# Radial functions computed with edges on partitions and turned on TensorE, one-hots built by groups of three pairs

**Profile.** The page is one execution under the profiler, slowest core; times in us unless marked ns, Lnnn a source line. Parts: engine busy times, 40 slices in busy tenths (PEclk is TensorE's granted clock), DMA queues, the critical chain, the costliest instruction groups (busy, mean ns, idle before and its releaser), DMA issues.

```text
span 710.5 us, 12768 instructions
## 1 busy us (share of the span) xinstructions
PE 540.6 (76%) x4214; PEld 251.3 (35%) x4223; DVE 529.1 (74%) x1185; ACT 391.7 (55%) x712; POOL 386.3 (54%) x410
## 2 busy tenths in 40 slices
PE   4566675878787778788877687787888675589996
PEld 2322232433333333333333243333334253344442
DVE  6575588879889879978888898987878663354283
ACT  4254365766667766666766676666667253343200
POOL 8657666566666666666666666666664042025300
PEclk9557899899999999999999999999999897689999
DMA  8787789898997897897898888789896130000021
GB/s 239 257 251 225 221 234 275 252 255 221 274 270 226 261 270 226 255 245 256 243 259 251 250 249 253 222 240 256 255 335 199 58 106 1 0 1 0 2 90 56
DMA packets 57653, 142.81 MB, mean 201 GB/s; under 512 B 10354, under 2 KB 29470, under 8 KB 57578
## 3 DMA queue, kind: packets, MB, share of 16 engines
q0 software_dynamic: 25600, 104.02, 49.8%
q1 hardware_dynamic: 19866, 20.29, 9.3%
q10 hardware_dynamic: 12112, 17.57, 9.1%
HBM read 119.31 MB, written 12.33 MB: 185 GB/s over the span
## 4 chain that ended last, share of the span: by engine, by line
PE 45%; DVE 20%; issue 14%; ACT 7%; another core or an unknown queue 7%; DMA 3%; ACTq 1%; POOL 1%; DVEq 1%; POOLq 0%
PE psum L1407 9%; PE psum L1307 8%; PE psum L1301 6%; PE psum L1283 6%; DVE side L1026 5%; PE psum L1271 4%; ACT side L695 3%; PE psum L1292 3%; DVE side L1023 3%; ACT side L703 2%; DVE hot L1014 2%; PE psum L1376 2%; PE psum L1315 1%; DVE work L1026 1%
## 5 line engine op out<-in xcount | busy, mean ns | idle before, releaser
L562 POOL DMA_INDIRECT side<-node_table,src_c x234 | 234.0, 1000 | 130.0 <-remote 50.0
L695 ACT ACTIVATE side<-key_no,less_key 128x320 bf16<-128x320 f32 x314 | 159.1, 555 | 6.9 <-DVE less_key L989 2.0
L1307 PE MATMUL psum<-side,hot 128*32 128x128 f32 x1404 | 124.8, 288 | 30.8 <-issue 30.6
L1301 PE MATMUL psum<-side,hot 128*32 128x512 f32 x468 | 134.2, 640 | 1.5 <-issue 0.8
L703 ACT ACTIVATE side<-side,one_f 128x640 bf16<-128x640 bf16 x157 | 128.8, 820 | 10.5 <-remote 8.2
L1010 DVE TENSOR_TENSOR side<-node_no,slow_c 128x256 bf16<-128x256 f16 x157 | 66.3, 422 | 71.9 <-remote 62.7
L1283 PE MATMUL psum<-side 128*128 128x320 bf16 x314 | 73.5, 317 | 60.4 <-issue 48.2
L1026 DVE TENSOR_TENSOR side<-side,psum 128x768 f32<-128x768 f32 x117 | 110.6, 945 | 0.0
L562 POOL DMA_INDIRECT work<-node_table,src_c x80 | 80.5, 1006 | 54.7 <-issue 24.2
L1307 PEld LDWEIGHTS psum<-side,hot 128*32 128x32 f32 x1404 | 73.8, 113 | 59.0 <-issue 57.3
L1271 PE MATMUL psum<-w2s,radial 123*128 123x384 bf16 x314 | 83.4, 349 | 8.9 <-DVE work L1026 5.3
(11 more groups left out here) (192 smaller groups left out, 703.6 us busy)
## 6 DMA issues: line engine op xcount, KB each, us to landing
radial<-xw ACTq DMA_DIRECT2D x48, 180.0 KB
xw<-rc_rows SPq DMA_DIRECT2D x18, 360.0 KB
side<-node_table,src_c POOLq DMA_INDIRECT x234
sum_rows<-stage SPq DMA_DIRECT2D x208, 16.0 KB
sum_rows<-zeros_bf SPq DMA_DIRECT2D x1, 2688.0 KB, 11.4
node_table<-work ACTq DMA_DIRECT2D x8, 320.0 KB, 4.2
side<-sum_rows ACTq DMA_DIRECT2D x10, 256.0 KB, 4.6
xw<-in_x SPq DMA_DIRECT2D x1, 2304.0 KB
```

The source lines that it names most:

```text
L562: g.indirect_dma_start(out=rows[i % SLOT_PAIRS][:, j, :], out_offset=None, in_=node_table, in_offset=bass.IndirectOffsetOnAxis(ap=src_c[:, ...
L695: a.activation(key_off[:, b, j, :], key_no[:, :], ACT.Abs, bias=less_key[:, t:t + 1]).then_inc(L["key_off_made"], 1)
L1301: mm(bank[b][j * SPAN:(j + 1) * SPAN, :], hot[:, i % HOTS, j, 0, :], rows[s][:, j, 0:4 * C], start=first, stop=True, skip_group_check=True)
L1307: last = mm(bank[b][(2 + j) * SPAN:(3 + j) * SPAN, k * C:(k + 1) * C], hot[:, i % HOTS, j, 1 + k, :], rows[s][:, j, 4 * C:5 * C], start=fi ...
```

**Timings so far.**

- timed runs: median 647.41 us (645.03 to 652.15, 3 runs)
- span of the one profiled execution: 710.5 us
- busy of that span: PE 540.6, PEld 251.3, DVE 529.1, ACT 391.7, POOL 386.3 us
- instructions: PE 4214, PEld 4223, DVE 1185, ACT 712, POOL 410
- chain that ended last: PE 45%, DVE 20%, "issue" 14%, ACT 7%, unknown queue 7%, DMA 3%
- moved by DMA: 142.81 MB in 57653 packets

**Computes.**

```
x_j = x[src]; v_j = x_j[:, :384].reshape(E,128,3); s_j = silu(x_j[:, 384:] @ W1 + b1) @ W3 + b3
n   = 1 .. 20
rbf = sqrt(2/R_CUT) * sin(n*pi*r/R_CUT) / r                    # r: one distance per edge
cut = 0.5 * (cos(pi*r/R_CUT) + 1) * (r < R_CUT)
s1, s2, s3 = split(s_j * (rbf * cut @ W2 + b2))                # "basis": E x 384
msg = [v_j * s1 + s3 * edge_attr,  s2]
x   = x + segment_sum(msg, dst)
```

**Change tried.** Six things change, all ahead of or in the pass.

- **Radial functions.** `r` is turned on PE in the start to one edge a partition (`r_c`, 324 columns), and the cutoff factor is computed there (`coef_c`). No `rc_rows`, no broadcasts, no ones rows by DMA, no `load_stack`. A piece is now 40 tiles (20 pairs), 8 pieces: `cells` holds 84 words a tile. The six DVE instructions work on 128x40x20 elements, ACT has one sine and one copy. The three bf16 parts are the high halves of f32 words, read with a step of two.
- **Turning.** For each four tiles (`turn_stack`) PE multiplies eight 64-column windows of `cells` with a bf16 identity into PSUM, and ACT copies the 128x512 result to `stacks` as bf16 (`take_stack`), from which `basis` takes its weights. There are 79 such quads.
- **One-hots by group.** `receiver_hots` makes both receiver one-hots for a group of 6 tiles in two instructions, `sender_hots` the senders' in one. Its output has the tile number innermost (`src_hot[:, b, :, 0:T]`), compared with a precomputed `node_wide` and with `slow_c` broadcast over the middle axis.
- **Counts by group.** `count(n)` issues its matmuls for a whole group together, one group late, the last one after the last `combine`.
- **Shifts.** All `shift` matrices are made in one instruction in the start.
- **Places.** `take_sums` and `take_total` come earlier in ACT's order. Piece 0's angle, rounding and remainder stand before the last `table_vec`, the other three steps at the head of the pass. The load of `x` no longer waits for the last piece.

```diff
+            def turn_stack(q):
+                if q % PIECE_QUADS == 0:
+                    pe.wait_ge(L["low_made"], q // PIECE_QUADS + 1)
+                    pe.wait_ge(L["wave_copied"], q // PIECE_QUADS + 1)
+                if q:
+                    pe.wait_ge(L["stack_taken"], q)
+                for j in range(QUAD):
+                    for h in range(2):
+                        last = mm(bank[7][h * WINDOW:(h + 1) * WINDOW, j * P:(j + 1) * P], window(QUAD * q + j, h),
+                                  ident_bf[:, :], start=True, stop=True)
+                last.then_inc(L["stack_turned"], 1)
...
-                v.tensor_tensor(src_hot[:, h, :, :], node_no[:, :].unsqueeze(1).to_broadcast((P, 2, P)),
-                                slow_c[:, pair].unsqueeze(2).to_broadcast((P, 2, P)), ALU.is_equal
-                                ).then_inc(L["src_hot_made"], 1)
...
+            def sender_hots(n):
+                t, b = tiles_of(n), n % 2
+                T = t.stop - t.start
+                if n >= 2:
+                    dve.wait_ge(L["counted"], n - 1)
+                v.tensor_tensor(src_hot[:, b, :, 0:T], node_wide[:, :, 0:T],
+                                slow_c[:, t].unsqueeze(1).to_broadcast((P, P, T)), ALU.is_equal).then_inc(L["src_hot_made"], 1)
...
+            def take_stack(q):
+                act.wait_ge(L["stack_turned"], q + 1)
+                if q >= STACK_BUFS:
+                    act.wait_ge(L["basis_made"], 2 * (q - STACK_BUFS) + 2)
+                a.copy(stacks[:, q % STACK_BUFS].rearrange("p t e -> p (t e)"), bank[7]).then_inc(L["stack_taken"], 1)
...
-            sp.wait_ge(S["rc_made"], 1)
-            sp.dma_start(rc_rows[1].rearrange("(g f) -> g f", f=GE), coef).then_inc(S["coef_stored"], 16)
-            load_r(1)
-            sp.wait_ge(S["coef_stored"], 16)
-            load_coef(0)
...
                 for i in range(PAIRS):
-                    count(i)
                     pe.wait_ge(L["products_made"], 2 * i + 2)
                     if i + 2 < PAIRS:
                         basis(i + 2)
+                    if i % 2 == 0 and i // 2 + 2 < QUADS:
+                        turn_stack(i // 2 + 2)
                     add_up(i)
                     if i >= GP and i == GP * group_of(i) + 1:
                         combine(group_of(i) - 1)
+                    if i >= GP and i % GP == 0 and i // GP < LG:
+                        count(i // GP - 1)
                 combine(LG - 1)
+                count(LG - 1)
```

More of the change, by code:

```diff
@@ L69, in build @@
     EXTRA = -(-N // SPAN)
-    TABLE_STEPS = 9
+    TABLE_STEPS = 10
     FAR = 2.0 ** 20
@@ L297, in through, with piece_slots, after, piece_cells @@
             return (n + of - 1 - b) // of
-        def rc_piece(k, i):
-            piece = rc_rows[k, i * PG:(i + 1) * PG].rearrange("(c f) -> c f", c=CHUNKS)
-            return piece.unsqueeze(0).to_broadcast((N_RBF, CHUNKS, PC))
         def filter_bank(w):
             return bank[5 + w % FILTER_BANKS]
-        def piece_at(i):
-            return 0 if i == 1 else PIECE_PAIRS * (i - 1) - 8
-        def piece_pairs(step):
-            return {piece_at(i) + step: i for i in range(1, PIECES)}
-        def stores_past(pair):
-            return -(-(pair - 6) // GP)
+        def piece_slots(k):
+            return {[s for s in range(PIECE_PAIRS * (p - 1), PIECE_PAIRS * p) if s % GP][k]: p for p in range(1, PIECES)}
+        def after(slots):
+            return {s + 1: p for s, p in slots.items()}
+        def piece_cells(p, k, n=1):
+            return cells[:, p % 2, :, k * N_RBF:(k + n) * N_RBF]
+        def high_half(p, k):
+            halves = cells[:, p % 2].bitcast(BF16).rearrange("p t (e h) -> p t e h", h=2)
+            return halves[:, :, k * N_RBF:(k + 1) * N_RBF, 1]
         def more_passes(eng):
@@ L552, in _ @@
             g.tensor_copy(w2s[:, :], wb).then_inc(S["w2_made"], 1)
-            pool.wait_ge(S["lo_made"], 1)
-            for q in range(PARTS):
-                g.dma_start(radial[q * N_RBF:(q + 1) * N_RBF, 0:PG].rearrange("p (c f) -> p c f", c=CHUNKS),
-                            part[:, STACK[q], :]).then_inc(S["first_stack"], 16)
             split_bias(C3, 2 * C3, 10)
@@ L714, in take_total @@
                 a.copy(stage[:, n % STAGES, :], bank[4 + n % 2][:, 0:C]).then_inc(L["sums_taken"], 1)
-            sine_at, high_at, middle_at = piece_pairs(3), piece_pairs(5), piece_pairs(7)
-            stack_at = {piece_at(1) + 10 + q // 2: (1, (q, q + 1)) for q in range(0, PARTS, 2)}
-            for i in range(2, PIECES):
-                stack_at.update({piece_at(i) + 9 + q: (i, (q,)) for q in range(PARTS)})
+            sine_at, copy_at = after(piece_slots(2)), after(piece_slots(4))
             def key_pass(first):
+                if not first:
+                    sine(0)
+                    copy_wave(0)
+                for q in range(2):
+                    take_stack(q)
                 for i in range(PAIRS + 1):
@@ L975, in _ @@
             table_vec(8)
+            dve.wait_ge(S["pool_const"], 12)
+            angles(0)
+            near(0)
+            remainder(0)
             dve.wait_ge(S["base_spread"], 1)
@@ L1063, in message_pass @@
+            def message_pass(rows_in=None):
+                if rows_in is not None:
+                    angles(0)
+                    near(0)
+                    remainder(0)
+                scaled(0)
+                less_high(0)
+                low_part(0)
+                receiver_hots(0)
                 for i in range(PAIRS):
                     messages(i, rows_in)
-                    if rows_in is None:
-                        piece_steps(i)
-                    if i % GP == 0 and i // GP < LG:
-                        shifts(i // GP)
@@ L1069, in message_pass @@
-                    if i > GP and (i - 1) % GP == 0:
-                        add_counts((i - 1) // GP - 1)
-                for n in range((PAIRS - 2) // GP, LG):
-                    add_counts(n)
+                    n = i // GP
+                    if i % GP == 0 and n + 1 < LG:
+                        receiver_hots(n + 1)
+                    if i % GP == 1 and n < LG:
+                        sender_hots(n)
+                    if i % GP == 2 and n >= 1:
+                        add_counts(n - 1)
@@ L1074, in _ @@
+                    for step, slots in steps_at:
+                        if i in slots:
+                            step(slots[i])
+                add_counts(LG - 1)
             dve.wait_ge(S["uv_made"], 1)
@@ L1211, in _ @@
             pe.wait_ge(S["pool_const"], 2)
+            pe.wait_ge(S["ld_r"], 32)
+            for j in range(TJ):
+                last = turn_(bank[4][:, j * GR:(j + 1) * GR], r_r[:, j * P:(j + 1) * P], ident[0:GR, 0:GR])
+            last.then_inc(S["r_turned"], 1)
             pe.wait_ge(S["ld_s"], 32)
```

454 lines of the change are left out of this document (200 added, 254 removed).

**Effect.** New time over old: 0.962, so faster.

| | before | after |
|---|---|---|
| median of the timed runs beside each other, us | 647.11 | 622.35 (620.86 to 628.44) |
| ratio, with 95% interval | 1 | 0.962 (0.956 to 0.968) |
| repeated in a second comparison | 644.11 | 622.93, ratio 0.963 (0.956 to 0.970) |
| span of a profiled execution, us | 710.5, taken again: 647.1 | 619.0, taken again: 622.0 |

So 25 us less; 618 had been forecast. Where an execution took over 1.5% longer than the fastest of its kernel, the medians in this document leave it out. The span of the changed kernel's first profiled execution lies 1.9 us under that execution's timed value. The 63 us by which the first profiled execution of before stood above its timed runs are gone when it is profiled again.

The account below looks back on a forecast made before the run. DVE was taken to bound the timed pass (412 of 434 us), with POOL's 392 us of gathers next and longest after the change. 647.4 - 6 (start) - 27 (pass) + 3.5 (end) = 617.9, so 618 us; 8-in-10 range 598 to 645.

Parts of the forecast that it names:

- The sum: Whole kernel: 647.4 less 6 for the start, less 27 for the pass, plus 3.5 for the end, 617.9 us.
- The stall as the profile's own: Message pass: PE's stop in each group, 1.2 us a group or 63 us, belongs mostly to the profiled execution.
- The rival by which PE's records would slow the timed runs (719): Pass: PE instructions per group are limited in timed runs too, so the pass takes 508 us; chance 0.08.
- DVE bounds the timed pass, and POOL is 20 us behind it: Pass before the change: DVE's work 412 us of 434, POOL's gathers 314 x 1.25 = 392 us.
- The sign against it: Against the unchanged-pass rival: DVE hardly waits for a gather in the pass, and POOL waits for sums.
- The pass, -27: Message pass: falls from 434 to 407 us, with POOL's 392 us of gathers the longest sum.
- POOL does not bind: Pass: POOL sets no bound and DVE takes the fast rate; pass 385, result 596 us, chance 0.07.
- the gain is not there: Pass: timed runs already go by the gathers, so only start and end move; 645 us, chance 0.08.
- DVE's terms: Pass after: products 229, counts 21, one-hots 72 to 93, pieces 38; in all 360 to 381 us.
- PE as bound (0.15): Pass: turning and stepped weights cost more, PE 420 us, 433 with waits; result 645 us, chance 0.15.
- Start, -6: Before the pass: rc_rows store and read back, 11 us, vanish, DVE steps enter; -6 us, bounds -1 and -9.
- End, +3.5: After the pass: the last count stands behind the last combine; +3.5 us, bounds 0 and 5.

Follow-up runs that it names:

- the kernel with the reduction: Changed kernel with an extra DVE reduction of 576 elements (one SBUF input, 18 values written) in each group; 634.50 us, ratio 0.985.
- sender slow: Changed kernel with the senders' group one-hot written tile outermost, the sender's number broadcast innermost; 628.98 us, ratio 0.970.

**Why the prediction was right, point by point.**

**The sum was right, 618 against 622, and so was the bound of the changed kernel.** POOL sets the pass. Half the gathers give 26 us back, half the bytes nothing. The closeness of the numbers is partly luck. The gain of the pass was forecast 8 us too high, and the start and the end came out better than forecast by 1.5 us and by 1.5 to 5.5. And the 407 us forecast for the pass, against 411 from the first product's start (52.5) to the last one's end (463.4), had 11 us for waits on top of 396 at a steady 1.25. POOL's waits for sums were 8 us; the larger part was the 19 us of long gathers, which the sum didn't have.

**The stall as the profile's own: right.** The second profile has none of the 63 us. The rival by which PE's records would slow the timed runs (719) is out: there are 800 more matmuls in the pass and the result is faster.

**"DVE bounds the timed pass, and POOL is 20 us behind it": the step that failed.** DVE's 412 us were right (411 with half the gathers). POOL's term, 314 x 1.25 = 392, was mis-sized: the spacing came from one stretch without a long gather, and the mean over the pass was 426.7 / 313 = 1.36 before and 411.9 / 313 = 1.32 after. POOL stood at 427, over DVE. The sign against it was misread as well: "DVE hardly waits for a gather in the pass" rests on the earlier trace rows, which begin after the last gathers have landed, and "POOL waits for sums" on the profile with the stall. In the second profile DVE waits 14.4 us for gathers and POOL 7 us for sums.

**The pass, -27: measured -19.** Two errors. The pass before was taken as what is left of 647 less 60 and 153, 434 us; by the second profile it is 428 from first to last product, and the end is 159 from there. And the gain was taken as DVE's 434 coming down to POOL's 392 plus waits. In truth both came down. DVE's one-hots took its work from 412 to 368 us, and this was needed: with the one-hots small again DVE held the pass at 428. POOL came down from 427 to 412 us, because DVE holds its gathers less: 34 us of excess before, 19 after. Of the 34, 29.9 us belong to gathers that began in the shift and the three one-hots behind it, and 9.1 of the 19 to gathers in one-hots. That the larger and faster one-hots did this is not shown: with small ones at the group's place, the shift out of the pass and a wait between most of them, the excess was 12.4 us, but POOL waited for sums there. What the runs do show is that slower senders' one-hots bring some of it back (25 us).

**"POOL does not bind" (596) and "the gain is not there" (645):** neither came true, but each had a point. 596 is what the changed kernel does with half its gathers. The second said that the timed pass already went by the gathers, which was so. It missed that their cost depends on DVE.

**DVE's terms.** Receivers' one-hots 1.07 us a group against 0.93 (a wait between the two of them costs 0.1); senders' 0.47 against the low end 0.46; pieces as forecast. In all DVE is busy 368 us from first to last product against 360 to 381.

**PE.** A quad takes 0.35 us, the low bound, where I took 0.72. The low bound was for column halves that overlap; the rows show the time but not the overlap itself. The step of eight makes a load 147 ns instead of 99, 15 us in all, half of the 31 that I bounded it by. The count in one run of six is busy 1.05 us against 3 x 0.43 in the earlier trace rows, 12 us in all where I took 16. PE as bound (0.15) is excluded: 19 us more of it cost nothing.

**Start, -6: measured -7.5**, within the bounds; the first gather is 9 us sooner, but the first product waits 1.89 us for the basis, so it is the turned weights that are late there now. **End, +3.5: measured between -2 and +2.** L1061 does start 4.6 us further behind the last product's end than L1107 did (8.7 and 4.1), so the mechanism was as told. But the stage after it had waited 2.33 us before for the sums to be read back, so it starts only 2.3 us further behind (12.8 and 10.5), and the end as a whole differs by 4 us between two executions of the changed kernel.

**What to carry to other kernels.**

Price a queue of gathers by its first and last issue over the whole pass, not by one stretch, and look at what the other engines run when a long one begins. If GpSimd's indirect DMAs are at the bound, look at VectorE's instructions with two SBUF inputs, and at a TENSOR_SCALAR from SBUF to SBUF, even where VectorE has slack: each one that a gather meets holds it to its end, and a row of them without a wait holds it to the end of the row. Products with an input in PSUM and a reduction didn't hold gathers here. And when a profiled execution stands far above the timed runs, profile again before anything is reasoned from it.

**What the runs showed of the hardware.**

- Gathers of 128 rows of 2,560 bytes, issued by POOL, start 1.25 us apart at best, and so do gathers of half the bytes.
- A gather that begins while DVE runs an instruction with two SBUF inputs starts its 0.95 us when that instruction ends, or the row of such instructions that follows without a wait (a span of 1.67 us at 119.96). None of 2,231 was held by a product or a count that reads PSUM, and none of 32 by a reduction of 753 ns.
- One SBUF input is no safeguard: all four gathers that began early in a 128x800 fp32 TENSOR_SCALAR of 0.57 us were held.
- What DVE runs when the gather starts decides: one that begins in a product isn't held by a one-hot that starts 0.18 us later (254.27 and 254.45 us in the kernel with the reduction).
- A one-hot of 128x768 (f16 in, bf16 out) with one input broadcast in its middle axis takes 0.47 us start to start; with the innermost axis broadcast 0.86 (sender slow, 114.12 to 114.98 us).
- Weights of 128x128 bf16 read with a step of eight load in 147 ns, without in 99. Eight pairs of a 64-column load and a 128-column matmul take 0.35 us.
